# Both halves of a decoded FFN weight made in one product, by ScalarE for odd units and by GpSimd for even ones

## The chip, the cores and the metric

The kernel runs on the eight cores of one Trainium2 chip, the same program on each, with no exchange between them. Two cores share one of four sequences, and each computes the attention and FFN output of half of its query rows. The metric is the device time in microseconds (us) of the slowest core; lower is better. Three runs of the kernel before gave 256.94, 258.49 and 273.41 us, median 258.49. One execution was profiled: 257.43 us, in which the slowest core shows a span of 255.6 us from its first to its last instruction. The 1.8 us between the two lie around the program.

## The reference

A layer norm feeds two branches: causal attention with a linear bias by distance, and a gated FFN whose weights come as 4-bit codes with one 16-bit scale for every 128 of them. The output is `x + attention * silu(ffn)`.

```python
def _dequant_fp4(packed_i32, scales_f16, group_size):
    nib = w[:, :, None] >> shifts & jnp.uint32(15)
    vals = _FP4_LUT[nib.astype(jnp.int32)].reshape(out_f, in_p * 8)
    s_full = jnp.repeat(s, group_size, axis=1)
    return vals * s_full
...
gate, up = (gate_up[..., :I], gate_up[..., I:])      # I = 1408
h = jax.nn.silu(gate) * up
y = jnp.einsum('bsi,hi->bso', h, w_down)
...
x = x + s * g          # s = attention(layernorm(x)), g = silu(y / rms(y))
```

Per core 1024 tokens of 512 numbers come in (512 of them are its own queries), 16 heads of 32, 2816 rows of gate and up codes and 512 rows of down codes.

## The kernel before

**Two halves for every operand.** TensorE multiplies in 16 bit. Every 32-bit operand is split into a high half (its value rounded to 16 bit) and a low half (what is left), and each product takes three matmuls: high by high, high by low, low by high. ScalarE (ACT) usually makes the high half and VectorE (DVE) or GpSimd (POOL) the low one.

**Steps.** After a prologue (layer norm, transposed tokens, values, the first queries and keys) the program runs 66 steps. Steps 0 to 63 are 16 heads of 4 query tiles; their scores are 256, 1024, 512 and 768 columns wide, in this order. In step s TensorE (PE) does the scores of step s + 2 (L744), turns the probabilities of step s - 1 (L669, 128x128 fp32 pieces into two PSUM banks `pt`), multiplies those of step s - 2 by the values (L764), and then works off the pieces that `fill_plan` gave this step (L677): the projections of later queries and keys, gate and up tiles, and from step 48 the down product `y`. DVE adds the bias and takes the maximum of a score tile (`masked_max`, L1058); ACT takes the exponential (L871), later the high half of the turned probabilities (L847); DVE their low half (L1009). Only when it is read may PE fill a `pt` bank again. Each engine works strictly in the order in which its instructions are written.

**The weights' units.** The 4-bit codes come in 9 batches; a batch has 4 units (the last has 3), 35 in all, numbered d. A unit is 128 rows by 512 columns (256 for units 20 to 23). DVE turns a batch's codes into 8-bit floats in `code_bits` with six instructions (`decode`, L1032 to L1045). Then a unit takes three instructions on three engines:

- POOL multiplies the codes by their scales into a 32-bit buffer `staged` (`dec_scaled`, L577),
- ACT copies that to 16 bit, the high half (`dec_to_hi`, L881),
- DVE subtracts the high half from it, the low half (`dec_to_lo`, L1116).

`staged` has two places, so POOL may begin unit d only when DVE has finished unit d - 2. The halves lie in one of ROWS = 4 row tiles in `x_region`, from where a transposing DMA, issued by the queue of SyncE (SP, `turn_weights`, L514), brings them into `wgu_sb` (gate and up) or `wdn_sb` (down). PE waits for that DMA before the first matmul that uses the weights (`weights_ready`).

**Where the units stand.** Units 0 to 3 are made in the prologue, whose order on ACT and PE is the list `PROLOGUE`; gate tile 0 is PE's first piece in step 0 and needs all four. The others have steps of their own (`dec_at`): units 4 to 7 in steps 2 to 5, 8 to 15 in steps 8 to 15, 16 to 19 in 22 to 25, 20 to 23 in 29 to 32, 24 to 27 in 34 to 37, 28 to 31 in 39 to 42, 32 to 34 in 44 to 46. In its step ACT does, in this order: exponential of the step, high halves of the step before, readings of finished tiles, then the unit.

**SP's queue** also loads each head's queries and keys (`load_heads`, 4 DMAs L489 and 4 L496); in the prologue those of head 0 stand between the transposes of units 1 and 2. They wait for the high and low halves of the first query and key tiles (`qk`), made by ACT (`qk_out`, L859 and L866) and POOL (`qk_to_lo`, L565).

## Time and profile before

| what | us |
|---|---|
| median of 3 runs (lowest, highest) | 258.49 (256.94, 273.41) |
| the profiled execution | 257.43 |
| its span on the slowest core | 255.6 |
| PE busy | 239.0 (93%) |
| DVE busy | 207.5 (81%) |
| ACT busy | 166.6 (65%) |
| POOL busy | 108.2 (42%) |

A busy PE is not a PE at its peak, since matmuls overlap and their ends are modelled. A share of the whole span is an average over stages that have different limits, so the stages are read one by one. A stage is bounded by the engine that has no idle time in it while the others wait.

### The profile page before, as it was taken

To read this page: it belongs to the slowest core of one execution; us is meant where nothing else is said; L and a number is where in the kernel's file an instruction comes from. 1 tells how busy PE (TensorE), PEld (TensorE's weight loads), DVE (VectorE), ACT (ScalarE), POOL (GpSimd) and SP (SyncE) were. 2 spreads that over 40 slices of the span, in tenths; PEclk is the share of its full clock that TensorE was granted. 3 is DMA by queue.
4 is the path that set the end of the run, shared out by engine and by line. 5 is a ranking of instruction groups with operands and counts; after the bars stand their busy time and mean duration, and the time that the engine had idled before them with its cause. 6 is when DMAs were issued, how large, how long until landed. Compare 5 with 4: busy or idle time off the path is not lost.

```text
span 255.6 us, 5247 instructions; the slowest of 8 cores (253.1 to 255.6 us)
## 1 busy us (share of the span) xinstructions
PE 239.0 (93%) x1813; PEld 138.6 (54%) x1813; DVE 207.5 (81%) x448; ACT 166.6 (65%) x295; POOL 108.2 (42%) x122
## 2 busy tenths in 40 slices
PE   6889999599897988999999999999999999999993
PEld 2344444255563554566575655655666666666541
DVE  4669966658999999978989999999898668777245
ACT  2533565358897677867866896878676578678220
POOL 2016786105537362343540774626540340306683
PEclk9999999889999999999999999999999999999998
DMA  6998334426363636332463313574889320310004
GB/s 173 271 303 227 104 60 98 102 60 94 90 76 83 122 90 128 84 113 64 90 99 71 73 39 75 117 149 105 88 111 186 110 53 13 99 65 4 1 3 164
DMA packets 49803, 25.93 MB, mean 101 GB/s; under 512 B 38128, under 2 KB 44400, under 8 KB 49648
## 3 DMA queue, kind: packets, MB, share of 16 engines
q1 hardware_dynamic: 49776, 25.59, 45.8%
q8 instruction: 15, 0.25, 0.4%
q14 instruction: 12, 0.10, 0.1%
HBM read 9.58 MB, written 1.05 MB: 42 GB/s over the span
## 4 chain that ended last, share of the span: by engine, by line
PE 68%; DVE 16%; issue 6%; DMA 4%; ACT 3%; SPq 1%; DVEq 0%; ACTq 0%
PE work L677 40%; PE pt L669 12%; PE ops L764 5%; DVE pt_sb L1009 4%; PE longs L744 3%; DVE x_region L1116 3%; DMA h_region<-in_wqkv 3%; DVE scores_sb L1058 3%; PE longs L778 2%; PE shorts L744 2%; DMA wgu_sb<-x_region 1%; PE work L778 1%; PE shorts L778 1%; DVE code_bits L1040 1%; ACT tf L859 1%
## 5 line engine op out<-in xcount | busy, mean ns | idle before, releaser
L847 ACT ACTIVATE pt_sb<-pt 128x512 f16<-128x512 f32 (+1 forms) x96 | 46.9, 523 | 32.6 <-PE pt L669 32.2
L677 PE MATMUL work<-xT,wgu_sb 128*128 128x512 f16 x264 | 64.1, 384 | 2.7 <-DMA wgu_sb<-x_region 2.7
L1009 DVE SCALAR_TENSOR_TENSOR pt_sb<-pt,pt_sb 128x512 f16<-128x512 f32 (+1 forms) x96 | 54.6, 596 | 14.4 <-ACT pt_sb L847 14.1
L871 ACT ACTIVATE scores_sb<-scores_sb,mn 128x256 f32<-128x256 f32 (+1 forms) x64 | 53.1, 829 | 11.8 <-DVE mn L1058 11.4
L577 POOL TENSOR_TENSOR x_region<-code_bits,scales_f 128x512 f32<-128x512 fp8e5 (+1 forms) x35 | 36.6, 1052 | 28.5 <-DVE x_region L1116 25.1
L669 PE MATMUL pt<-ident,scores_sb 128*128 128x128 f32 x320 | 46.1, 274 | 0.9 <-DVE pt_sb L1009 0.6
L669 PEld LDWEIGHTS pt<-ident,scores_sb 128*128 128x128 f32 x320 | 37.1, 141 | 12.9 <-issue 5.3
L677 PEld LDWEIGHTS work<-xT,wgu_sb 128*128 128x128 f16 x264 | 24.2, 98 | 26.8 <-DVE vals L1074 3.1
L677 PE MATMUL work<-xT,wqkv_sb 128*128 128x512 f16 x144 | 34.2, 379 | 0.6 <-issue 0.6
L1058 DVE CUSTOM_DVE_ANT_0 scores_sb<-longs,dist 128x1024 f32<-128x1024 f32 (+1 forms) x32 | 34.6, 1082 | 0.0
L677 PE MATMUL work<-wqkv_sb,h_region 128*128 128x512 f16 x132 | 31.4, 379 | 0.0
L602 POOL TENSOR_TENSOR h_region<-th,h_region 128x512 f16<-128x512 f32 x11 | 13.0, 1183 | 43.2 <-ACT h_region L913 43.2
L764 PEld LDWEIGHTS ops<-vals,pt_sb 128*128 128x128 f16 x640 | 27.9, 97 | 4.6
L764 PE MATMUL ops<-vals,pt_sb 128*128 128x66 f16 x640 | 29.8, 193 | 0.0
L1116 DVE TENSOR_TENSOR x_region<-x_region 128x512 f16<-128x512 f32 (+1 forms) x35 | 27.6, 790 | 1.9 <-ACT x_region L881 1.9
L565 POOL TENSOR_TENSOR qk_nat<-tf,qk_nat 128x512 f16<-128x512 f32 x12 | 14.8, 1231 | 16.8 <-ACT qk_nat L866 16.8
L881 ACT CAST x_region<-x_region 128x512 f16<-128x512 f32 (+1 forms) x35 | 20.8, 594 | 0.9 <-POOL x_region L577 0.8
L677 PEld LDWEIGHTS work<-xT,wqkv_sb 128*128 128x128 f16 x144 | 13.3, 98 | 14.3 <-issue 0.8
L677 PE MATMUL work<-wqkv_sb,xT 128*128 128x512 f16 x84 | 18.9, 379 | 1.1 <-DVE xT L1007 1.1
L1058 DVE CUSTOM_DVE_ANT_0 scores_sb<-shorts,dist 128x256 f32<-128x256 f32 (+1 forms) x32 | 17.6, 548 | 2.9 <-PE shorts L744 2.9
L677 PEld LDWEIGHTS work<-wqkv_sb,h_region 128*128 128x128 f16 x132 | 12.0, 98 | 11.6
L744 PE MATMUL longs<-k,q 128*128 128x512 f16 x64 | 17.7, 359 | 0.3 <-DVE mn L1058 0.2
(79 smaller groups left out, 274.6 us busy)
## 6 DMA issues: line engine op xcount, KB each, us to landing
k<-qk_nat SPq DMA_DIRECT2D x64, 64.0 KB, 2.0
h_region<-in_wqkv SPq DMA_DIRECT2D x12, 256.0 KB, 8.4
q<-qk_nat SPq DMA_DIRECT2D x64, 32.0 KB, 1.8
x_region<-in_x SPq DMA_DIRECT2D x3, 512.0 KB, 9.4
x_region<-in_wo SPq DMA_DIRECT2D x1, 1024.0 KB, 7.4
x_region<-in_x SPq DMA_DIRECT2D x1, 1024.0 KB, 6.8
out<-x_region SPq DMA_DIRECT2D x4, 256.0 KB, 2.1
code_region<-in_gu_packed SPq DMA_DIRECT2D x1, 704.0 KB, 7.9
```

Source lines behind the costliest of these rows:

```text
L565: nc.gpsimd.tensor_tensor(qk_nat[:, buf, 1, cols], tf[:, i % 2, :], qk_nat[:, buf, 0, cols], ALU.subtract).then_inc(qk_lo, 1)
L577: nc.gpsimd.tensor_tensor(staged[:, d % 2, 0:dec_width(d)].rearrange("p (t n) -> p t n", n=P), made, scales, ALU.mult).then_inc(dec_made, 1)
L669: mm = nc.tensor.transpose(pt[u % 2][:, i * P:(i + 1) * P], source(i), ident[:, :])
L677: mm = nc.tensor.matmul(dst, *terms[i], start=(i == 0), stop=(i == n - 1))
L744: mm = nc.tensor.matmul(slots[s % 2][:, c:e], q4[:, h % 2, i * P:(i + 1) * P], k4[:, h % 2, c:e], start=True, stop=True)
L764: mm = nc.tensor.matmul(dst, pt_sb[:, place, c, b * P:(b + 1) * P], vals[:, t, h, :], start=(t == 0 and c == 0), stop=(t == 2 * i + 1 and ...
L847: nc.scalar.activation(dst, src, ACT.Copy, scale=scale).then_inc(unit_hi, 1)
L871: nc.scalar.activation(scores_of[n], scores_of[n], ACT.Exp, bias=mn[:, s % 4:s % 4 + 1], scale=-1.0).then_inc(exp_done, 1)
L881: nc.scalar.copy(dec_rows_of(d, 0), staged[:, d % 2, 0:dec_width(d)]).then_inc(dec_hi, 1)
L1009: nc.vector.scalar_tensor_tensor(out=dst, in0=src, scalar=scale, in1=hi, op0=ALU.mult, op1=ALU.subtract).then_inc(unit_lo, 1)
L1058: nc.vector.tensor_tensor_reduce(scores_of[n], slots[s % 2][:, 0:WIDTH[n]], dist[:, S - WIDTH[n]:S], -SLOPES[s // QT] / QK_SCALE ** 2, 3e3 ...
L1116: nc.vector.tensor_tensor(dec_rows_of(d, 1), staged[:, d % 2, 0:dec_width(d)], dec_rows_of(d, 0), ALU.subtract).then_inc(dec_lo[1], 1)
```

## The change

Each scale is cut to a shorter one (`cut_scales`: the two lowest bits of the 16-bit float are cleared), and what was cut off is kept as a second scale. Code times cut scale and code times rest are each exact in 16 bit, so the high half and the low half are two independent products of the same codes. One engine makes both halves of a unit, with no 32-bit buffer and no subtraction. Units with odd d are made by ACT in eight instructions of 128 columns each (four for the narrow ones), because its scale is one number per partition; units with even d by one POOL instruction of 1024 columns (512). There are 8 row tiles instead of 4. The schedule moves a little: units 12 to 15 now stand in steps 13 to 16, 24 to 27 in 35 to 38, 32 to 34 in 45 to 47, and some decodes one step later. In the prologue all four transposes are issued ahead of head 0's loads. The load of `wo` waits for the last units' transposes instead of their low halves.

```diff
-ROWS = 4
+ROWS = 8
...
-                ("qk", 0), ("x", 6), ("x", 7), ("dec", 0), ("v", 4), ("dec", 1), ("qk", 1), ("dec", 2), ("qk", 2),
-                ("v", 5), ("dec", 3), ("v", 6), ("v", 7)]
+                ("qk", 0), ("x", 6), ("x", 7), ("dec", 0), ("dec", 1), ("v", 4), ("dec", 2), ("dec", 3), ("qk", 1),
+                ("qk", 2), ("v", 5), ("v", 6), ("v", 7)]
...
-            bits_from[k] = max(bits_from[k - 1] + 4, dec_from[k - 2] + batches[k - 2][3], BITS_FROM)
+            bits_from[k] = max(bits_from[k - 1] + 4, dec_from[k - 2] + batches[k - 2][3] + (k < 5), BITS_FROM)
...
-    LO_BY_DVE = [True for d in range(DECS)]
+    MAKER = ['act' if d % 2 else 'pool' for d in range(DECS)]
...
-            turn_weights(0)
-            turn_weights(1)
+            for d in range(first_dec[1]):
+                turn_weights(d)
             load_heads(0)
-            turn_weights(2)
-            turn_weights(3)
             load_heads(1)
...
-            def dec_scaled(d):
-                nc.gpsimd.tensor_tensor(staged[:, d % 2, 0:dec_width(d)].rearrange("p (t n) -> p t n", n=P), made,
-                                        scales, ALU.mult).then_inc(dec_made, 1)
+            def make_dec(d):
+                dec_free(pool, d)
+                no = dec_width(d) // P
+                nc.gpsimd.tensor_tensor(
+                    dec_rows[d % ROWS][:, :, 0:dec_width(d)].rearrange("p c (t n) -> p c t n", n=P),
+                    dec_codes(d).unsqueeze(1).broadcast_to([P, 2, no, P]),
+                    dec_scales(d).unsqueeze(3).broadcast_to([P, 2, no, P]), ALU.mult).then_inc(dec_made["pool"], 1)
...
-            nc.gpsimd.tensor_scalar(scales_f32[:, :], scales_in[:, :], DEC_SCALE, None, ALU.mult).then_inc(scales_done, 1)
-            dec_scaled(0)
-            dec_scaled(1)
-            qk_to_lo(0)
-            dec_scaled(2)
-            qk_to_lo(1)
-            dec_scaled(3)
-            qk_to_lo(2)
+            pool.wait_ge(scales_short, 1)
+            nc.gpsimd.tensor_scalar(scales_f32[:, 0, :], scales_cut[:, :], DEC_SCALE, None,
+                                    ALU.mult).then_inc(scales_short, 1)
+            nc.gpsimd.tensor_tensor(scales_f32[:, 1, :], scales_in[:, :], scales_cut[:, :],
+                                    ALU.subtract).then_inc(scales_short, 1)
+            pool.wait_ge(scales_short, 3)
+            nc.gpsimd.tensor_scalar(scales_f32[:, 1, :], scales_f32[:, 1, :], DEC_SCALE, None,
+                                    ALU.mult).then_inc(scales_done, 1)
+            for d in range(first_dec[1]):
+                if MAKER[d] == "pool":
+                    make_dec(d)
+            for i in range(3):
+                qk_to_lo(i)
...
-            def dec_to_hi(d):
-                nc.scalar.copy(dec_rows_of(d, 0), staged[:, d % 2, 0:dec_width(d)]).then_inc(dec_hi, 1)
+            def make_dec(d):
+                dec_free(act, d)
+                for c in range(2):
+                    for n in range(dec_width(d) // P):
+                        mm = nc.scalar.activation(dec_rows_of(d, c)[:, n * P:(n + 1) * P], dec_codes(d)[:, n, :],
+                                                  ACT.Copy, scale=dec_scales(d)[:, c, n:n + 1])
+                mm.then_inc(dec_made["act"], 1)
...
-            def dec_to_lo(d):
-                dve.wait_ge(dec_hi, d + 1)
-                nc.vector.tensor_tensor(dec_rows_of(d, 1), staged[:, d % 2, 0:dec_width(d)], dec_rows_of(d, 0),
-                                        ALU.subtract).then_inc(dec_lo[1], 1)
+            def cut_scales():
+                dve.wait_ge(scales_loaded, 32)
+                nc.vector.tensor_scalar(scales_cut[:, :].bitcast(U32), scales_in[:, :].bitcast(U32), 0xFFFCFFFC, None,
+                                        ALU.bitwise_and).then_inc(scales_short, 1)
```

`dec_free` holds the waits of a maker: the batch's codes, the scales, and the transpose of unit d - 8 that frees the row tile. `cut_scales` is one short DVE instruction ahead of the first decode.

**ACT in the prologue**, from the turned tokens 6 and 7 (`xT`) to the first split of the second weight group (`wqkv_sb`). Before:

```order
L847 ACTIVATE xT<-pt 128x4x128 x2
L881 CAST x_region<-x_region 128x512
L892 ACTIVATE vals<-work 128x16x32
L881 CAST x_region<-x_region 128x512
L859 ACTIVATE tf<-work,colb,col 128x512
L866 CAST qk_nat<-tf 128x512
L881 CAST x_region<-x_region 128x512
L859 ACTIVATE tf<-work,colb,col 128x512
L866 CAST qk_nat<-tf 128x512
L892 ACTIVATE vals<-work 128x16x32
L840 ACTIVATE wqkv_sb<-h_region 128x4x128
L881 CAST x_region<-x_region 128x512
```

The same place in the changed kernel:

```order
L856 ACTIVATE xT<-pt 128x4x128 x2
L887 ACTIVATE x_region<-code_bits,scales_f 128x128 x8
L900 ACTIVATE vals<-work 128x16x32
L887 ACTIVATE x_region<-code_bits,scales_f 128x128 x8
L868 ACTIVATE tf<-work,colb,col 128x512
L875 CAST qk_nat<-tf 128x512
L868 ACTIVATE tf<-work,colb,col 128x512
L875 CAST qk_nat<-tf 128x512
L900 ACTIVATE vals<-work 128x16x32
L849 ACTIVATE wqkv_sb<-h_region 128x4x128
```

Four casts (units 0 to 3) have become two groups of eight (units 1 and 3), and both groups now stand ahead of the reading of query and key tile 1 (`tf`, `qk_nat`), ahead of which two casts stood.

**POOL in the prologue**, from the scales to the scaled value bias `bv_sb`. Before:

```order
L628 TENSOR_SCALAR scales_f<-scales_in 128x132
L577 TENSOR_TENSOR x_region<-code_bits,scales_f 128x512 x2
L565 TENSOR_TENSOR qk_nat<-tf,qk_nat 128x512
L577 TENSOR_TENSOR x_region<-code_bits,scales_f 128x512
L565 TENSOR_TENSOR qk_nat<-tf,qk_nat 128x512
L577 TENSOR_TENSOR x_region<-code_bits,scales_f 128x512
L565 TENSOR_TENSOR qk_nat<-tf,qk_nat 128x512
L637 TENSOR_SCALAR bv_sb<-bv_sb 128x512
```

In the changed kernel:

```order
L635 TENSOR_SCALAR scales_f<-scales_cut 128x132
L637 TENSOR_TENSOR scales_f<-scales_in,scales_cut 128x132
L640 TENSOR_SCALAR scales_f<-scales_f 128x132
L586 TENSOR_TENSOR x_region<-code_bits,scales_f 128x1024 x2
L580 TENSOR_TENSOR qk_nat<-tf,qk_nat 128x512 x3
L648 TENSOR_SCALAR bv_sb<-bv_sb 128x512
```

Two more instructions on the scales stand first; the units' products no longer alternate with the low halves of the query and key tiles, which all come after them.

**ACT in steps 8 to 10**, from the exponential of step 8 (256 columns). Before:

```order
L871 ACTIVATE scores_sb<-scores_sb,mn 128x256
L847 ACTIVATE pt_sb<-pt 128x512
L847 ACTIVATE pt_sb<-pt 128x256
L881 CAST x_region<-x_region 128x512
L840 ACTIVATE wqkv_sb<-h_region 128x4x128
L871 ACTIVATE scores_sb<-scores_sb,mn 128x1024
L847 ACTIVATE pt_sb<-pt 128x256
L913 CAST h_region<-th 128x512
L881 CAST x_region<-x_region 128x512
L840 ACTIVATE wqkv_sb<-h_region 128x4x128
L871 ACTIVATE scores_sb<-scores_sb,mn 128x512
```

In the changed kernel:

```order
L880 ACTIVATE scores_sb<-scores_sb,mn 128x256
L856 ACTIVATE pt_sb<-pt 128x512
L856 ACTIVATE pt_sb<-pt 128x256
L849 ACTIVATE wqkv_sb<-h_region 128x4x128
L880 ACTIVATE scores_sb<-scores_sb,mn 128x1024
L856 ACTIVATE pt_sb<-pt 128x256
L921 CAST h_region<-th 128x512
L887 ACTIVATE x_region<-code_bits,scales_f 128x128 x8
L849 ACTIVATE wqkv_sb<-h_region 128x4x128
L880 ACTIVATE scores_sb<-scores_sb,mn 128x512
```

The cast of the even unit (8) is gone, that of the odd one (9) is now eight instructions, and the next step's exponential stands behind them.

## Rows read from the trace of the kernel before

**Rows 1.** Stretches (start:end, us): busy of PE, PEld, DVE, ACT, POOL; PE clock, DMA.
```profile
57.70:105.35 47.65, 42.97 (x364) 25.17 (x362) 46.17 (x100) 37.84 (x67) 22.32 (x23) 1.00 0.54 98
105.35:147.79 42.44, 42.44 (x367) 26.82 (x367) 37.99 (x85) 32.37 (x59) 17.79 (x22) 1.00 0.38 82
147.79:160.17 12.38, 11.97 (x100) 6.97 (x99) 12.00 (x26) 9.97 (x18) 7.70 (x8) 1.00 0.29 64
160.17:193.95 33.78, 33.64 (x289) 20.81 (x290) 32.46 (x73) 26.55 (x47) 16.07 (x17) 1.00 0.72 114
```
**Rows 2.** PE at the loop's start (start, us): timeline; the chain, later; the stretch.
```profile
48.54 3.02 PE L677 MATMUL work<-xT,wgu_sb 128*128 128x512 f16 x8 [2.68 <-DMA wgu_sb<-x_region]
...
55.58 1.73 PE work L677 x8
...
48.54:52.60 4.06, 4.06 (x13) 1.74 (x13) 1.14 (x3) 1.15 (x1) 0.00 (x0) 0.58 0.35 86
```
**Rows 3.** Timeline of POOL and of DVE at the fourth unit of the prologue.
```profile
43.31 1.42 POOL L577 TENSOR_TENSOR x_region<-code_bits,scales_f 128x512 f32<-128x512 fp8e5 x1 [1.59 <-DVE code_bits L1045]
43.75 1.54 DVE L1116 TENSOR_TENSOR x_region<-x_region 128x512 f16<-128x512 f32 x1
```
**Rows 4.** Groups by line and shape: count, busy us, mean ns of one, idle before.
```profile
L1116 DVE TENSOR_TENSOR x_region<-x_region 128x512 f16<-128x512 f32 x31 | 24.8, 800 | 1.4 <-ACT x_region L881 1.4
L881 ACT CAST x_region<-x_region 128x512 f16<-128x512 f32 x31 | 19.2, 619 | 0.8 <-POOL x_region L577 0.8
L881 ACT CAST x_region<-x_region 128x256 f16<-128x256 f32 x4 | 1.6, 401 | 0.1
L840 ACT ACTIVATE wo_sb<-x_region 128x512 f16<-128x512 f32 x4 | 2.5, 631 | 0.0
L926 ACT ACTIVATE x_region<-th,rr_out 128x512 f32<-128x512 f32 x4 | 2.9, 726 | 0.8 <-DVE th L1100 0.8
L577 POOL TENSOR_TENSOR x_region<-code_bits,scales_f 128x512 f32<-128x512 fp8e5 x31 | 33.9, 1097 | 28.5 <-DVE x_region L1116 25.1 <-DVE code_bits L1045 3.4
L565 POOL TENSOR_TENSOR qk_nat<-tf,qk_nat 128x512 f16<-128x512 f32 x12 | 14.8, 1231 | 16.8 <-ACT qk_nat L866 16.8
L628 POOL TENSOR_SCALAR scales_f<-scales_in 128x132 f32<-128x132 f16 x1 | 0.8, 841 | 0.0
L1033 DVE TENSOR_SCALAR code_bits<-code_region 128x256 uint32<-128x256 uint32 x7 | 2.9, 417 | 0.0
```
**Rows 5.** Timeline of ACT: two instructions in a row.
```profile
74.21 0.62 ACT L881 CAST x_region<-x_region 128x512 f16<-128x512 f32 x1
74.72 0.64 ACT L840 ACTIVATE wqkv_sb<-h_region 128x512 f16<-128x512 f32 x1
```
**Rows 6.** Prologue timeline of SP's loads; on the page, their landing (the last number).
```profile
37.91 2.51 SPq L489 DMA_DIRECT2D q<-qk_nat  x4
40.47 2.49 SPq L496 DMA_DIRECT2D k<-qk_nat  x4
...
k<-qk_nat SPq DMA_DIRECT2D x64, 64.0 KB, 2.0
```
**Rows 7.** Stretches, busy time of ACT's casts L881 alone, with their count.
```profile
57.70:105.35 47.65, 6.81 (x11) 1.00 0.54 98
160.17:193.95 33.78, 4.95 (x8) 1.00 0.72 114
```
**Rows 8.** Timeline of ACT in steps 23 and 24, and PE's next transposes.
```profile
121.62 0.62 ACT L881 CAST x_region<-x_region 128x512 f16<-128x512 f32 x1
122.14 0.51 ACT L871 ACTIVATE scores_sb<-scores_sb,mn 128x256 f32<-128x256 f32 x1
123.47 0.87 ACT L847 ACTIVATE pt_sb<-pt 128x512 f16<-128x512 f32 x2 [0.83 <-PE pt L669]
...
125.72 0.38 PE L669 MATMUL pt<-ident,scores_sb 128*128 128x128 f32 x2
```
**Rows 9.** One line of DVE's decode: shortest, median and longest ns.
```profile
L1033 DVE TENSOR_SCALAR code_bits<-code_region x9: 247/286/1187, 28.6 to 166.3; 128x256 uint32<-128x256 uint32 x7, 128x128 uint32<-128x128 uint32 x1, 128x192 uint32<-128x192 uint32 x1
```

More of the change, by code:

```diff
@@ L424, in dec_rows_of, with made, dec_in, dec_codes @@
             return dec_rows[d % ROWS][:, c, 0:dec_width(d)]
-        def lo_made(d):
-            return dec_lo[LO_BY_DVE[d]], sum(LO_BY_DVE[e] == LO_BY_DVE[d] for e in range(d + 1))
+        def made(d):
+            return dec_made[MAKER[d]], MAKER[:d + 1].count(MAKER[d])
         def turned_count(d):
             return 16 * sum(1 + (dec_width(e) < 4 * P) for e in range(d % ROWS, d + 1, ROWS))
-        def dec_blocks(d):
+        def dec_in(d):
+            return dec_turned[d % ROWS], turned_count(d)
+        def dec_codes(d):
             k = batch_of[d]
@@ L438, in dec_blocks, with dec_scales, dec_free @@
             _, _, no, ng = batches[k]
-            made = code_bits[:, k % 2, 0:no * ng, :, :].bitcast(F8).rearrange("p (t g) q b -> p g t (q b)", g=ng)[:, g, :, 0:256:2]
+            return code_bits[:, k % 2, 0:no * ng, :, :].bitcast(F8).rearrange(
+                "p (t g) q b -> p g t (q b)", g=ng)[:, g, :, 0:256:2]
+        def dec_scales(d):
+            k = batch_of[d]
             at = scale_at[k]
-            scales = scales_f32[:, at:at + no * ng].rearrange("p (t g) -> p g t", g=ng)[:, g, :]
-            return made, scales.unsqueeze(2).broadcast_to([P, no, P])
+            _, _, no, ng = batches[k]
+            return scales_f32[:, :, at:at + no * ng].rearrange("p c (t g) -> p g c t", g=ng)[:, d - first_dec[k], :, :]
+        def dec_free(engine, d):
+            engine.wait_ge(codes, batch_of[d] + 1)
+            engine.wait_ge(scales_done, 1)
+            if d >= ROWS:
+                engine.wait_ge(*dec_in(d - ROWS))
+            else:
+                engine.wait_ge(unit_full, unit["x", d] + 1)
         block = ctx.enter_context(nc.Block())
@@ L506, in turn_weights @@
                     sp.wait_ge(work_full, number["qk", 3 * GROUPS - 1] + 1)
-                sp.wait_ge(*lo_made(d))
+                sp.wait_ge(*made(d))
                 if kind == "gu" and no < 4:
@@ L531, in _ @@
                     if h == HEADS - 2:
-                        sp.wait_ge(dec_lo[0], LO_BY_DVE.count(False))
-                        sp.wait_ge(dec_lo[1], LO_BY_DVE.count(True))
+                        for d in range(DECS - ROWS // 2, DECS):
+                            sp.wait_ge(*dec_in(d))
                         sp.dma_start(wo_in, wo).then_inc(wo_loaded, 16)
@@ L566, in qk_to_lo @@
                                         ALU.subtract).then_inc(qk_lo, 1)
-            def dec_scaled(d):
-                pool.wait_ge(codes, batch_of[d] + 1)
-                if d == 0:
-                    pool.wait_ge(scales_done, 1)
-                    pool.wait_ge(unit_full, unit["x", 5] + 1)
-                if d >= 2:
-                    pool.wait_ge(*lo_made(d - 2))
-                made, scales = dec_blocks(d)
-                nc.gpsimd.tensor_tensor(staged[:, d % 2, 0:dec_width(d)].rearrange("p (t n) -> p t n", n=P), made,
-                                        scales, ALU.mult).then_inc(dec_made, 1)
-            def dec_to_lo(d):
-                pool.wait_ge(dec_hi, d + 1)
-                nc.gpsimd.tensor_tensor(dec_rows_of(d, 1), staged[:, d % 2, 0:dec_width(d)], dec_rows_of(d, 0),
-                                        ALU.subtract).then_inc(dec_lo[0], 1)
+            def make_dec(d):
[5 more added lines that the diff above has]
+                    dec_scales(d).unsqueeze(3).broadcast_to([P, 2, no, P]), ALU.mult).then_inc(dec_made["pool"], 1)
             def head_out(h):
@@ L638, in _ @@
             for s in range(LAST + 1):
-                if s - 1 in dec_at and not LO_BY_DVE[dec_at[s - 1]]:
-                    dec_to_lo(dec_at[s - 1])
-                if s + 1 in dec_at:
-                    dec_scaled(dec_at[s + 1])
                 for kind, i in ENDED[s]:
@@ L649, in _ @@
                     nc.gpsimd.tensor_scalar(bo_sb, bo_sb, V_SCALE * W_SCALE, None, ALU.mult).then_inc(bias_done, 1)
+                if s + 1 in dec_at and MAKER[dec_at[s + 1]] == "pool":
+                    make_dec(dec_at[s + 1])
                 if s in (LAST - 3, LAST - 2):
@@ L961, in _ @@
                     out_to_hi(OUT_STEP[s])
-                if s in dec_at:
-                    dec_to_hi(dec_at[s])
+                if s in dec_at and MAKER[dec_at[s]] == "act":
+                    make_dec(dec_at[s])
                 if s == LAST:
@@ L1026, in decode @@
                 if k >= 2:
-                    dve.wait_ge(dec_made, first_dec[k - 1])
+                    for maker in sorted(set(MAKER)):
+                        if maker in MAKER[:first_dec[k - 1]]:
+                            dve.wait_ge(dec_made[maker], MAKER[:first_dec[k - 1]].count(maker))
                 words = words.rearrange("p t (g w) -> p t g w", w=16)
@@ L1193, in _ @@
                     out_to_lo(OUT_STEP[s])
-                if s in dec_at and LO_BY_DVE[dec_at[s]]:
-                    dec_to_lo(dec_at[s])
                 if s == LAST:
```

25 lines of the change are left out of this document (8 added, 17 removed).

## The prediction

> **What bounds the kernel now.** I read the stretches first [rows 1]. Their bounds are the starts of PE's transposes at steps 2, 17, 32, 36 and 48, so the first holds 15 steps, the second 15, the third 4, the fourth 12. In the second PE is busy in all of its 42.44 us: there PE sets the pace, 2.83 us a step, and nothing taken from DVE can help. In the first DVE is busy for 46.17 of 47.65 us while PE idles 4.7 us: DVE sets the pace, and at PE's 2.83 us a step the 15 steps would take 42.4. The third is like the first (DVE 12.00 of 12.38, PE idle 0.41); four steps at 2.83 are 11.3. In the fourth both are full, PE idle only 0.14. After step 48 no unit is made, so I leave the rest as it is.
>
> Then the loop's start. PE stands 2.68 us before gate tile 0, until the last transposing DMA of units 0 to 3 has landed [rows 2]. That DMA was late because the fourth unit's low half took DVE 1.54 us where the mean is 0.80, beside a POOL instruction that began at 43.31 and ended at 44.73 [rows 3, 4]. After the wait the granted clock is 0.58 of full speed over 4.06 us, so mostly at 1.2 and not 2.4 GHz; PE had idled just before. Eight matmuls take 3.02 us there and 1.73 later [rows 2].
>
> So before a gain can show, work must leave DVE in steps 2 to 16 and 32 to 35, or the weights of the first gate must come earlier. The question is what takes DVE's place.
>
> **The change, part by part.**
>
> *DVE* loses 35 subtractions, 31 of 800 ns and 4 short ones [rows 4]. In the first stretch 12 go, 12 x 0.80 = 9.6 us: DVE is left with 36.6 us of work in 47.65 and no longer sets the pace. It gains one short instruction on 132 columns in the prologue.
>
> *POOL* loses 35 products of 1097 ns and gets 18 of twice the columns, about 2.1 us each (two of them half as long) [rows 4]. Its total stays within 2 us of before, and it works in less than half of every stretch [rows 1]. Its units have several steps until PE uses them, so I cost it at nothing in the loop; without that cover an even unit would cost its extra 1 us.
>
> *ACT* loses 35 casts and gets 17 groups of eight (two of them of four). No ACT instruction of 128 columns with a scale per partition is in the trace, so I build its price. A cast lasts 619 ns for 512 columns and 401 for 256 [rows 4], so 0.85 ns a column, and 292 for 128. A scale taken from memory adds about 95 (726 against 631, same shapes) [rows 4]: 387. In a row the next begins 0.51 us after one of 0.62 [rows 5], an overlap of 0.11. So a block costs 0.28 us and a unit 8 x 0.28 = 2.25 us, against 0.51 for the cast. Bounds: 0.18 a block if the scale is free (1.45 a unit), 0.387 if blocks don't overlap (3.1). I take 2.25, because both effects are in rows of ACT.
>
> In the first stretch ACT is busy 37.84 us with 11 casts [rows 1, 7]. Without them (11 x 0.51 = 5.6) and with 6 odd units (5 to 15) it has 37.84 - 5.6 + 13.5 = 45.7 us of work. That is more than PE's 42.4: **ACT takes DVE's place**, and 9.6 us less on DVE buys at most 47.65 - 45.7 = 1.9 us. Some of ACT's waiting will stay, for an odd unit delays the next exponential and the next evictions of `pt`, which PE waits for; I take 0.5 us. Gain here: **1.4** (with the bounds: 37.84 - 5.6 + 8.7 = 40.9, so PE rules and the gain is about 4.5; or 50.8 and a loss of 3.2).
>
> In the second stretch ACT has 10 us of room, 32.37 of 42.44 [rows 1], and holds units 16 to 22. I set an odd unit into the timeline [rows 8]: unit 17 starts at 121.62 and ends at 123.9 instead of 122.13. The exponential behind it ends at 124.3, in time for PE's transposes at 125.72. The evictions of 123.47 move to 124.4, so DVE has their low halves 0.9 us later, some 0.25 us after PE wants them. Two full odd units and one or two narrow ones: **0.5 lost**.
>
> The third stretch gets the time of steps at PE's pace, 12.38 - 11.3: gain **1.0**.
>
> In the fourth ACT is busy 26.55 us with 8 casts [rows 1, 7]. With 5 odd units (25 to 33) it gets 26.55 - 4.1 + 11.25 = 33.7 of 33.78 us. ACT is then as full as PE, with no reserve, and PE had nothing to win here. The odd units now stand in even steps, ahead of the wide exponentials (1024 and 768 columns), so a unit delays PE by more than 0.25; I take 0.35 each, **1.7 lost** (bounds: 0 if ACT keeps 4 us of room, 4.2 if it has 38.0 us of work).
>
> *The loop's start.* POOL scales three times instead of once (0.84 us each [rows 4]), so I let units 0 to 3 start at about 31.8 instead of 30.65. POOL then makes units 0 and 2, ACT 1 and 3, by about 37; the four transposes go out ahead of head 0's loads and land by 41, well before PE needs them. The wait of 2.68 us goes, and with it the lower clock: 3.02 - 1.73 = 1.3 us more [rows 2]. What is late next is head 0's queries and keys. ACT reads key tile 1 only after units 1 and 3 (31.8 + 2.3, the values' 0.5, 2.3, then 1.4 for its two instructions: 38.4). POOL's low half takes 1.2 us more [rows 4], so the queries' loads start near 39.7, where they started at 37.91 [rows 6]. Eight issues of 0.62 us and the landing of 2.0 us [rows 6] then end at 46.7 instead of 45.0, and I let the first scores start 1.6 us later than now. Gain 2.68 + 1.3 - 1.6 = **2.4** (bounds 0, if the loads take all of it, and 4.0, if they are hidden).
>
> *Costed at nothing:* the eight row tiles (a unit waits for a transpose eight units back), the moved steps (weights come more than four steps ahead of their use), `wo` loaded some 3 us later (it is read ten us after it lands).
>
> **Sum:** 257.43 - 2.4 - 1.4 + 0.5 - 1.0 + 1.7 = 254.8 us, made against the profiled execution, which lies 1.1 under the median of the runs shown.
>
> **A rule that speaks against it.** Rows 3 show a DVE subtraction that lasted until 0.56 us after POOL's instruction had ended [rows 3], and the shortest, median and longest of one decode instruction are 247, 286 and 1187 ns [rows 9]. So some DVE work waits for whatever POOL is doing, and POOL's instructions become twice as long. The Trainium skill ("SBUF — State Buffer", section "Who interferes with whom") says that VectorE and GpSimd share one pair of ports as an exclusive lock, held for the whole instruction, against VectorE operations with two inputs in SBUF or in a two-port mode. By that rule, with which the trace agrees (1.54 us beside a POOL instruction that ended at 44.73), the decode would wait longer at each meeting.
>
> **The rivals.**
>
> *ACT gives way, all of DVE's relief is paid.* If a block costs 0.18, ACT stays under PE everywhere. The first stretch gains 4.5, the second and fourth lose nothing, the third stretch and the start gain 1.0 and 2.4 as forecast: 249.5. For it: ACT has waits of its own in every stretch. Against: both terms of the price are in the rows.
>
> *ACT becomes the bound, slower.* If blocks don't overlap, 3.1 us a unit: first stretch +3.2, fourth +4.2, second +1.0, third -1.0, start -2.4: 262.4. It decides from about 2.75 us a unit (0.34 a block), where the sum reaches zero. [...]
>
> *The start gains nothing.* If head 0's loads or the two units ahead of ACT's key tile take what the weights give, the rest of the sum is -0.2: 257.2.
>
> *POOL's longer instructions hold up DVE.* The decode's 42 full-sized instructions now lose about 0.13 us each (mean 417 against the median 286 [rows 4, 9]), 5.5 us in all. Twice as long a holder doubles that; if all of it reached PE, 254.8 + 5.5 = 260.3. Against: DVE has 9.6 us more room in the first stretch.
>
> **How the numbers follow.** My forecast, ACT in DVE's place with a small net gain (253 to 257): 0.47. All relief paid: 0.19. ACT the bound: 0.13. Start without gain: 0.12. POOL's lock: 0.09. A measurement of this kernel can tell about 2% (5.1 us) from no change. Faster by over 2% (under 252.3) holds the second case and a little of the first: 0.23. Slower by over 2% (over 262.6) holds half of the third and a rest: 0.10. Within 2%: 0.67. The range leaves out most of the two outer cases: 250.0 to 261.0; the likeliest case alone spans 253 to 257.
>
> **What would show it.** In the changed profile: ACT's blocks start about 0.28 us apart; ACT is busy over 95% in the first stretch and in steps 36 to 47, DVE clearly less than now; gate tile 0 follows the first scores without a wait and the granted clock stays at full speed there, while the first scores start after 46; PE's waits in the loop name evictions or exponentials, not DVE's maximum. I am wrong if blocks are well under 0.25 or over 0.34 us apart, if PE still waits for units 0 to 3, or if DVE's decode instructions last 2 us.

## The result and the profile after

| | before | after |
|---|---|---|
| median of 4 runs each, us | 258.01 | 263.87 |
| ratio, 95% interval | | 1.023 [1.018, 1.028] |
| the profiled execution, us | 257.43 | 262.71 |
| its span on the slowest core, us | 255.6 | 260.9 |
| DVE busy, us | 207.5 | 186.0 |
| ACT busy, us | 166.6 | 183.6 |
| POOL busy, us | 108.2 | 102.8 |

The kernel became 5.9 us slower and lies above the range (250 to 261); the chance given to slower by over 2% was 0.10. One of the four runs before (273.41 us) is left out of the ratio, and of four of the experiments below (new start, all units by GpSimd in halves and in quarters, odd units over two steps) only some cores' stretches are read, because half of the chip's cores kept a lower clock throughout in these runs.

The same stretches as in [rows 1], with the same bounds, in the changed kernel; columns as there. The bounds are the starts of PE's transposes of the probabilities of steps 2, 17, 32, 36 and 48. By the program's count PE makes these one step later, so here and below a step's time runs from the transposes of its own probabilities to those of the next step's:

```profile
53.82:104.77 50.95, 43.09 (x364) 25.25 (x362) 38.72 (x83) 44.44 (x102) 20.70 (x18) 1.00 0.47 87
104.77:148.57 43.80, 43.20 (x365) 26.67 (x366) 33.36 (x81) 35.72 (x75) 16.65 (x19) 1.00 0.40 85
148.57:159.99 11.42, 11.42 (x99) 7.21 (x99) 9.29 (x25) 9.21 (x21) 4.54 (x5) 1.00 0.37 80
159.99:198.88 38.89, 35.81 (x292) 21.65 (x290) 28.13 (x62) 31.75 (x75) 16.43 (x15) 0.96 0.47 93
```

Step 2 begins 3.9 us earlier than before (53.82 against 57.70). Steps 2 to 48 then take 145.06 us instead of 136.25: 3.3 more in the first stretch, 1.4 in the second, 1.0 less in the third, 5.1 more in the fourth. This is the slowest core; core 0 takes 143.64 us and the other six 145.1 to 145.3, and the last section says where core 0's 1.5 us come from. In the first and the fourth no engine is full: PE idles 7.9 and 3.1 us, ACT 6.5 and 7.1.

The loop's start, which answers to [rows 2] (PE's timeline, and the stretch around it):

```profile
45.47 0.28 PE L753 MATMUL shorts<-k,q 128*128 128x256 f16 x1 [0.22 <-DMA k<-qk_nat]
...
46.02 1.89 PE L686 MATMUL work<-xT,wgu_sb 128*128 128x512 f16 x8
```

The gate tile follows the scores without a wait, and its eight matmuls take 1.89 us instead of 3.02. The granted clock is 1.00 from 45.40 to 49.50.

What PE waited for in the loop, of the kernel before and then of the changed one (engine, line waited for: us in total, times, longest):

```profile
PE shorts L744 <- DVE mn L1058: 3.9, 4, 1.6
...
PE longs L744 <- DVE mn L1058: 0.2, 1, 0.2
```
```profile
PE longs L753 <- DVE mn L1069: 6.6, 4, 2.1
PE pt L678 <- DVE pt_sb L1018: 3.6, 8, 1.0
...
PE shorts L753 <- DVE mn L1069: 0.4, 1, 0.4
```

`longs` are the wide scores (1024 or 768 columns), `shorts` the narrow ones. Before, PE waited 3.9 us in all for narrow maxima and practically never for a wide one; now four waits for wide ones cost 6.6 us. The groups of the new units (count, busy us, mean ns of one):

```profile
L887 ACT ACTIVATE x_region<-code_bits,scales_f 128x128 f16<-128x128 fp8e5 x128 | 39.2, 393 | 0.0
L586 POOL TENSOR_TENSOR x_region<-code_bits,scales_f 128x1024 f16<-128x1024 fp8e5 x16 | 31.1, 1948 | 1.3 <-DVE code_bits L1056 1.2
```

Two of the four waits, behind the decodes of steps 7 and 9, in the timeline of DVE, POOL and PE (start, duration; the first two rows and 71.16 are one half of a decode):

```profile
69.67 0.28 DVE L1043 TENSOR_SCALAR raised<-code_region 128x256 uint32<-128x256 uint32 x1
69.87 1.26 DVE L1044 TENSOR_SCALAR code_bits<-code_region 128x256 uint32<-128x256 uint32 x1
...
70.94 1.96 POOL L586 TENSOR_TENSOR x_region<-code_bits,scales_f 128x1024 f16<-128x1024 fp8e5 x1
71.16 2.02 DVE L1051 SCALAR_TENSOR_TENSOR code_bits<-raised,code_bits 128x256 uint32<-128x256 uint32 x1
73.10 1.21 DVE L1069 CUSTOM_DVE_ANT_0 scores_sb<-longs,dist 128x1024 f32<-128x1024 f32 x1
...
74.38 0.50 PE L753 MATMUL longs<-k,q 128*128 128x512 f16 x2 [1.72 <-DVE mn L1069]
...
79.14 2.09 POOL L586 TENSOR_TENSOR x_region<-code_bits,scales_f 128x1024 f16<-128x1024 fp8e5 x1
79.50 2.02 DVE L1056 TENSOR_SCALAR code_bits<-code_bits 128x512 uint32<-128x512 uint32 x1
81.44 0.94 DVE L1069 CUSTOM_DVE_ANT_0 scores_sb<-longs,dist 128x768 f32<-128x768 f32 x1
...
82.45 0.60 PE L753 MATMUL longs<-k,q 128*128 128x512 f16 x2 [2.05 <-DVE mn L1069]
```

Two things meet here. A decode instruction whose median is 0.43 us lasts 2.02 and ends 0.3 us after the POOL instruction beside it (73.18 after 70.94 + 1.96 = 72.90; 81.52 after 79.14 + 2.09 = 81.23). And what stands right behind the decode on DVE is the maximum of a wide score tile. The decodes of batches 3, 4, 5, 6 and 8 stood in even steps before (6, 8, 12, 14, 16, 18, 28, 30, 38, 40) and stand in odd ones now, by the schedule's added `(k < 5)`. DVE's order in step s is: maximum of step s + 1, low halves, readings, decode. So a decode in an even step stands ahead of a narrow maximum (256 or 512 columns), one in an odd step ahead of a wide one. An odd step need not cost: batch 7 stands in steps 33 and 35 in both kernels, no POOL instruction falls on its decode in the changed one (0.28 to 0.43 us each), and that is the stretch that gained.

### The profile page after: what moved, and what is told of

The parts are those of the page before. It is cut to its first block, busy times and chain, and to the rows that moved or that the text cites. A ratio compares the mean times of both kernels' runs of the same rounds, so it can differ in the third digit from the quotient of the medians.

```text
span 260.9 us, 5261 instructions; the slowest of 8 cores (259.1 to 260.9 us)
## 1 busy us (share of the span) xinstructions
PE 240.8 (92%) x1813; PEld 138.9 (53%) x1813; DVE 186.0 (71%) x414; ACT 183.6 (70%) x388; POOL 102.8 (39%) x107
## 4 chain that ended last, share of the span: by engine, by line
PE 62%; ACT 16%; DVE 7%; issue 7%; DMA 4%; SPq 3%; DVEq 0%; ACTq 0%
PE work L686 36%; PE pt L678 11%; ACT x_region L887 6%; PE ops L773 5%; PE longs L753 3%; DMA h_region<-in_wqkv 3%; ACT scores_sb L880 3%; ACT pt_sb L856 3%; PE longs L787 2%; ACT tf L868 2%; DVE scores_sb L1069 2%; PE shorts L753 1%; DVE pt_sb L1018 1%; PE work L787 1%; PE shorts L787 1%
## 5 line engine op out<-in xcount | busy, mean ns | idle before, releaser
L1018 DVE SCALAR_TENSOR_TENSOR pt_sb<-pt,pt_sb 128x512 f16<-128x512 f32 (+1 forms) x96 | 54.7, 598 | 42.8 <-ACT pt_sb L856 42.4
L856 ACT ACTIVATE pt_sb<-pt 128x512 f16<-128x512 f32 (+1 forms) x96 | 47.0, 520 | 28.3 <-PE pt L678 27.6
L678 PE MATMUL pt<-ident,scores_sb 128*128 128x128 f32 x320 | 47.5, 277 | 4.4 <-DVE pt_sb L1018 3.6
L887 ACT ACTIVATE x_region<-code_bits,scales_f 128x128 f16<-128x128 fp8e5 x128 | 39.2, 393 | 0.0
L586 POOL TENSOR_TENSOR x_region<-code_bits,scales_f 128x1024 f16<-128x1024 fp8e5 (+1 forms) x18 | 33.2, 1849 | 1.3 <-DVE code_bits L1056 1.2
L580 POOL TENSOR_TENSOR qk_nat<-tf,qk_nat 128x512 f16<-128x512 f32 x12 | 14.1, 1174 | 34.1 <-ACT qk_nat L875 34.1
L596 POOL TENSOR_TENSOR xo<-ored,rsum 128x128 f32<-128x128 f32 x16 | 7.1, 446 | 22.8 <-DVE ored L1078 22.7
```

The costliest lines, as they stand in the source:

```text
L580: nc.gpsimd.tensor_tensor(qk_nat[:, buf, 1, cols], tf[:, i % 2, :], qk_nat[:, buf, 0, cols], ALU.subtract).then_inc(qk_lo, 1)
L586: nc.gpsimd.tensor_tensor(dec_rows[d % ROWS][:, :, 0:dec_width(d)].rearrange("p c (t n) -> p c t n", n=P), dec_codes(d).unsqueeze(1).broad ...
L678: mm = nc.tensor.transpose(pt[u % 2][:, i * P:(i + 1) * P], source(i), ident[:, :])
L856: nc.scalar.activation(dst, src, ACT.Copy, scale=scale).then_inc(unit_hi, 1)
L887: mm = nc.scalar.activation(dec_rows_of(d, c)[:, n * P:(n + 1) * P], dec_codes(d)[:, n, :], ACT.Copy, scale=dec_scales(d)[:, c, n:n + 1])
L1018: nc.vector.scalar_tensor_tensor(out=dst, in0=src, scalar=scale, in1=hi, op0=ALU.mult, op1=ALU.subtract).then_inc(unit_lo, 1)
```

## The experiments

Times are medians (the kernel before, run beside all but the four just named, 257.4 to 257.9); "loop" is steps 2 to 48 in the profiled execution (before 136.25, changed 145.06).

**One cause at a time, by leaving work out.** First ScalarE's units, cut from unit 8 on to one block, then GpSimd's, to 128 columns, then both.

```diff
-                for c in range(2):
-                    for n in range(dec_width(d) // P):
+                for c in range(1 if d >= ROWS else 2):
+                    for n in range(1 if d >= ROWS else dec_width(d) // P):
```

> From unit 8 on ScalarE makes one block of 128 columns of an odd unit instead of eight (four for the narrow ones); the rest of the row is left out. Theory A (ScalarE is full and its late exponentials and evictions hold TensorE): nearly all of what the loop lost from step 8 on comes back, 263.9 - 11 = about 253. Theory L (GpSimd's two-microsecond products hold VectorE's decode ahead of a maximum): only the waits at steps 15, 31 and 38 to 39 go, some 4.6 us, and TensorE still waits some 2 us for the maximum of step 9, 11 or 43: about 259.

Measured 257.06 us, 1.000 [0.997, 1.002]: 6.8 less than the changed kernel's 263.87. Loop 138.3 on five cores, 139.8 on three.

```diff
+                if d >= ROWS:
+                    nc.gpsimd.tensor_tensor(
+                        dec_rows[d % ROWS][:, 0, 0:P], dec_codes(d)[:, 0, :],
+                        dec_scales(d)[:, 0, 0:1].broadcast_to([P, P]), ALU.mult).then_inc(dec_made["pool"], 1)
+                    return
```

> From unit 8 on GpSimd makes 128 columns of an even unit instead of 1024; the rest is left out. Theory L: the three holds of VectorE near 71, 79 and 176 us go and with them TensorE's three waits and the lower clock after the third, 263.9 - 8.6 = about 255. Theory A: within 1.5 us of 263.9.

Measured 257.51 us, 1.000 [0.996, 1.003]: 6.4 less. Loop 139.42. Here no core's clock fell in the loop, so at least some 1.5 of the 6.4 us is the lower clock that the last section describes.

> Both of the runs before in one kernel, so from unit 8 on neither engine has work on the units. Both theories: TensorE sets the pace after step 8, 263.9 - 13 = about 251. If it is more than 254, something else than these two costs of the units holds the loop.

Measured 250.34 us, 0.974 [0.968, 0.980]; loop 132.66. The two cuts add up: each theory held a part, and neither was enough. Both cuts were made in the shifted schedule, and the runs without the shift below give each less.

**GpSimd's length, with the whole computation.** Each even unit as two instructions of 512 columns.

```diff
-                nc.gpsimd.tensor_tensor(
...
+                for c in range(2):
+                    mm = nc.gpsimd.tensor_tensor(
+                        dec_rows[d % ROWS][:, c, 0:dec_width(d)].rearrange("p (t n) -> p t n", n=P), dec_codes(d),
+                        dec_scales(d)[:, c, :].unsqueeze(2).broadcast_to([P, no, P]), ALU.mult)
+                mm.then_inc(dec_made["pool"], 1)
```

> The whole computation; every even unit is made by two GpSimd instructions of 512 columns instead of one of 1024. Theory L: VectorE is held for at most 1.05 us instead of 2, so about half of the 8.6 us comes back, 259 to 260. Theory A: no change, 263 to 264.5.

Measured 260.76 us, 1.012 [1.009, 1.015]: 3.1 less than the changed kernel, half of what cutting the instruction gave. The last instruction of the decode (shortest/median/longest ns) in the changed kernel, with halves, and with 128 columns:

```profile
L1056 DVE TENSOR_SCALAR code_bits<-code_bits x9: 293/427/2017, 29.9 to 178.0; 128x512 uint32<-128x512 uint32 x7, 128x256 uint32<-128x256 uint32 x1, 128x384 uint32<-128x384 uint32 x1
```
```profile
L1057 DVE TENSOR_SCALAR code_bits<-code_bits x9: 295/427/1154, 30.5 to 176.5; 128x512 uint32<-128x512 uint32 x7, 128x256 uint32<-128x256 uint32 x1, 128x384 uint32<-128x384 uint32 x1
```
```profile
L1061 DVE TENSOR_SCALAR code_bits<-code_bits x9: 295/426/505, 31.8 to 175.6; 128x512 uint32<-128x512 uint32 x7, 128x256 uint32<-128x256 uint32 x1, 128x384 uint32<-128x384 uint32 x1
```

The median stays, the longest follows GpSimd's instruction. (In the changed kernel seven of eight cores also lost some 1.5 us to the lower clock, with halves one core of eight.)

**ScalarE's units in two pieces.** Four blocks in the unit's step, four in the next; once with GpSimd's units whole, once cut to 128 columns.

```diff
...
-                if s in dec_at and MAKER[dec_at[s]] == "act":
-                    make_dec(dec_at[s])
+                for part in range(2):
+                    if s - part in dec_at and MAKER[dec_at[s - part]] == "act":
+                        make_dec(dec_at[s - part], (part,))
```

> As the changed kernel, but ScalarE makes the first four blocks of an odd unit in its step and the other four in the next step, so that no more than about 1.2 us stands ahead of an exponential. ScalarE's work is the same and nothing is left out. If what costs is 2.4 us in one piece ahead of the exponentials and evictions, most of the 6.8 us of ScalarE's share comes back: 258.5 to 260.5. If what costs is ScalarE's total work, 263 to 264.5.

Loop 140.9 on three of the four cores read, 2.8 less than core 0 of the changed kernel (143.64); in both the clock was low in step 8.

> GpSimd makes 128 columns instead of 1024 from unit 8 on (the rest of those units is left out), so that its instructions hold up nobody, and ScalarE makes each odd unit as four blocks in one step and four in the next, all of its work done. With GpSimd short and the odd units whole the time was 257.5 us, with both short 250.3. If the 2.4 us in one piece cost the difference, 251.5 to 254 us; if ScalarE's total work did, 257 to 258 us.

Measured 254.98 us, 0.989 [0.986, 0.992], loop 136.5: 2.5 us less than with whole odd units (257.51), where leaving nearly all of ScalarE's work out gave 7.2. Neither theory holds alone: a third of the cost is the piece in one place, the rest stays with the work.

**The start alone.** Units 0 to 3 in the new way, the order of `PROLOGUE` and of SP as in the change; units 4 to 34 staged, cast and subtracted as before.

```diff
-            turn_weights(0)
-            turn_weights(1)
+            for d in range(first_dec[1]):
+                turn_weights(d)
             load_heads(0)
-            turn_weights(2)
-            turn_weights(3)
...
-                    dec_to_hi(i)
+                    if i % 2:
+                        make_dec(i)
```

> Units 0 to 3 alone are made in the new way (ScalarE and GpSimd, before head 0's loads are issued); units 4 to 34 are staged, cast and subtracted as in the kernel before. In the changed kernel the transposes of step 2 begin 3.9 us earlier than before. If that gain belongs to the start alone and the loop then runs at its old pace, 257.5 - 3.9 = 253.6 us (253 to 254.5). If head 0's loads or the first stretch take it back, 256.5 to 257.5.

> The new start with the old loop once more, timed on a chip where both dies keep their clock: 257.6 - 4.1 = 253.5 us if the gain of the start stays whole to the end.

The second gave 255.48 us, 0.991 [0.988, 0.994], where 253.5 was expected. The loop takes 136.24 us, as before to a hundredth: the start doesn't touch it. The gain in time is 2.3 us (0.9% of 257.4), less than the 3.9 of the two profiled cores, because step 2 begins at 55.05 to 57.70 on the eight cores before and at 52.72 to 55.27 here, and the slowest core counts.

**All units by GpSimd.** Units 1 and 3 stay with ScalarE; the others as two instructions of 512 columns, then as four of 256.

```diff
-    MAKER = ['act' if d % 2 else 'pool' for d in range(DECS)]
+    MAKER = ['act' if d in (1, 3) else 'pool' for d in range(DECS)]
```

> ScalarE makes units 1 and 3 only; GpSimd makes all others, each in two instructions of 512 columns. Nothing is left out. With both causes away the time was 250.3 us. If ScalarE's units were the only cost that matters in the loop, 250 to 251.5. If GpSimd's instructions hold up VectorE (about 1 us at each meeting, twice as many meetings as with the even units alone), 252 to 256; I take 253.5.

> As with all loop units on GpSimd, but each unit in four instructions of 256 columns (the narrow ones in two). Nothing is left out. If a GpSimd instruction holds VectorE until it ends, the hold shrinks to about 0.55 us and the time falls by 1 to 2 us against two instructions of 512 columns. If the length of one instruction doesn't matter, the same time within 0.5 us, or more by what GpSimd's extra starts cost.

On the cores read the loop takes 140.0 us with halves (141.3 and 141.5 on two of the four, whose clock fell in step 10) and 135.8 with quarters, 4.2 less for the same work in shorter instructions (more than the 1 to 2 expected). What is left with quarters sits mostly in steps 9, 31, 39 and 41 (5.11, 4.22, 4.42 and 3.68 us against 3.42, 2.95, 2.95 and 3.31 before): all steps with a decode.

**Units 16 on as before.** Units 4 to 15 by GpSimd in quarters, the rest staged again.

> Units 1 and 3 by ScalarE, 0, 2 and 4 to 15 by GpSimd in four instructions of 256 columns each, units 16 to 34 staged, cast and subtracted as before. Nothing is left out; six row tiles instead of eight. By the stretches of the runs so far: the start as in the changed kernel (-4.1), the first stretch as with GpSimd's quarters (45.2 against 47.65 us), the others as before: 257.6 - 4.1 - 2.4 = 251.1 us. If GpSimd's double work in the first stretch makes weights late, 252 to 254.

Measured 254.08 us, 0.988 [0.986, 0.990]; expected 251.1. The first stretch came out at 45.21 us as foretold, but steps 17 to 31 took 43.26 and steps 36 to 47 35.88, although the code there differs from the kernel before only in the steps of the batches and in six row tiles for four. That pointed to the shift.

**The shift of the batches.** Added to the new start alone; taken from the version just told; taken from the changed kernel, as the only edit:

```diff
-            bits_from[k] = max(bits_from[k - 1] + 4, dec_from[k - 2] + batches[k - 2][3] + (k < 5), BITS_FROM)
+            bits_from[k] = max(bits_from[k - 1] + 4, dec_from[k - 2] + batches[k - 2][3], BITS_FROM)
```

> The new start and the old loop, with the changed kernel's rule for the batches (k < 5 one step later) added: nothing else. In the run with units 16 on as before, steps 17 to 48 took 2.4 us more than in the kernel before, and the steps of the batches are what differs there. If the shift costs by itself, the loop's steps 2 to 48 take 137 to 139 us instead of 136.2 and the time is 256.5 to 258; if it doesn't, 255 us as with the new start alone.

Measured 258.65 us, 1.003 [1.000, 1.006], loop 140.63 on the slowest core: 4.4 us more in the loop than with the new start alone, 3.2 in the time, in a kernel that has no GpSimd product of 1024 columns and no ScalarE unit in the loop. On five of the eight cores the loop takes 139.3 to 139.4, 3.1 more; on the other three the clock also fell in step 10. What PE waited for there:

```profile
PE longs L781 <- DVE mn L1104: 5.3, 6, 1.9
PE shorts L781 <- DVE mn L1104: 1.3, 2, 1.0
```

The waits have gone over from narrow maxima (3.9 us) to wide ones.

> The run with units 16 on as before, without the one-step shift of the batches. Nothing is left out. If the shift was what took the first stretch's gain back, steps 2 to 48 take 136.2 - 2.4 = 133.8 us and the time is 252 us; if it wasn't, 254 us again.

Measured 252.17 us, 0.978 [0.972, 0.983], loop 133.20.

> The changed kernel without the one-step shift of the batches, all else as it is. If the shift is a third cause beside ScalarE's units and GpSimd's long instructions, 260.5 to 262.5 us; if the two explain the loss, 263 to 265, or more, since VectorE's decode then waits for the units of the batch before it.

Measured 254.91 us, 0.989 [0.986, 0.993], loop 136.62: **9.0 us less than the changed kernel, for one step's shift**. My expectation had allowed 1.5 to 3.5. On no core does the clock fall in the loop, so at least some 1.5 of the 9.0 us is the lower clock. Its stretches, and its waits:

```profile
54.83:101.25 46.42, 42.31 (x363) 25.45 (x362) 39.15 (x88) 44.82 (x103) 20.49 (x18) 1.00 0.61 102
101.25:144.33 43.08, 42.75 (x368) 26.79 (x367) 34.28 (x80) 34.72 (x73) 16.65 (x19) 1.00 0.42 82
144.33:156.81 12.48, 11.72 (x100) 6.98 (x99) 9.64 (x23) 11.13 (x25) 6.79 (x6) 1.00 0.34 73
156.81:191.45 34.64, 33.71 (x290) 20.98 (x291) 27.04 (x64) 30.51 (x71) 14.55 (x14) 1.00 0.59 108
```
```profile
PE shorts L753 <- DVE mn L1069: 2.2, 3, 1.4
...
PE longs L753 <- DVE mn L1069: 0.6, 1, 0.6
```

The waits for the wide maxima are nearly gone (0.6 us). The decode of the same codes as at 69.67 and 79.50 above, with POOL's unit 8 and PE's wide scores, in its timeline:

```profile
68.37 0.28 DVE L1043 TENSOR_SCALAR raised<-code_region 128x256 uint32<-128x256 uint32 x1
68.57 0.29 DVE L1044 TENSOR_SCALAR code_bits<-code_region 128x256 uint32<-128x256 uint32 x1
68.89 0.43 DVE L1051 SCALAR_TENSOR_TENSOR code_bits<-raised,code_bits 128x256 uint32<-128x256 uint32 x1
69.23 0.42 DVE L1069 CUSTOM_DVE_ANT_0 scores_sb<-shorts,dist 128x256 f32<-128x256 f32 x1
...
71.96 1.91 POOL L586 TENSOR_TENSOR x_region<-code_bits,scales_f 128x1024 f16<-128x1024 fp8e5 x1
72.21 1.02 DVE L1018 SCALAR_TENSOR_TENSOR pt_sb<-pt,pt_sb 128x512 f16<-128x512 f32 x2 [0.21 <-ACT pt_sb L856]
...
73.51 0.49 PE L753 MATMUL longs<-k,q 128*128 128x512 f16 x2
...
75.13 0.43 DVE L1056 TENSOR_SCALAR code_bits<-code_bits 128x512 uint32<-128x512 uint32 x1
75.47 0.68 DVE L1069 CUSTOM_DVE_ANT_0 scores_sb<-shorts,dist 128x512 f32<-128x512 f32 x1
```

The decode now ends ahead of a narrow maximum (`shorts`), and its two parts lie on either side of POOL's instruction, which still takes 1.91 us but meets low halves of `pt` instead. Elsewhere POOL holds the decode as long as in the changed kernel, but ahead of a narrow maximum (batch 4, step 12):

```profile
86.62 1.95 POOL L586 TENSOR_TENSOR x_region<-code_bits,scales_f 128x1024 f16<-128x1024 fp8e5 x1
86.73 2.00 DVE L1044 TENSOR_SCALAR code_bits<-code_region 128x256 uint32<-128x256 uint32 x1
...
89.10 0.68 DVE L1069 CUSTOM_DVE_ANT_0 scores_sb<-shorts,dist 128x512 f32<-128x512 f32 x1
...
89.94 0.27 PE L753 MATMUL shorts<-k,q 128*128 128x256 f16 x1 [1.44 <-DVE mn L1069]
```

PE waits for that one too. In all it waits 2.8 us for maxima here and 7.0 in the changed kernel.

The shift moves decodes and, for batches 3, 6 and 8, their units as well. In steps 2 to 9 only the decode of batch 3 has moved (from steps 6 and 8 to 7 and 9), and no unit has. These steps take 29.3 us on all eight cores of the changed kernel and 25.2 without the shift: 4.1 us by the place of that decode alone. In the pair with staged units it is 27.6 against 25.7.

**The two other causes, without the shift.**

> The changed kernel without the one-step shift, and ScalarE making one block of each odd unit from unit 8 on (the rest of those units is left out). With the shift, the same cut took 6.8 us off. If ScalarE's units cost that much wherever the batches stand, 254.9 - 6.8 = 248 us; if they cost it mostly because of the shift, 252.5 to 254.5.

Measured 251.13 us, 0.976 [0.973, 0.980], loop 132.75: 3.8 us less than the unshifted kernel (6.8 with the shift).

> The changed kernel without the one-step shift, and GpSimd making 128 columns instead of 1024 from unit 8 on (the rest of those units is left out). With the shift the same cut took 6.4 us off. If GpSimd's long instructions cost that much wherever the batches stand, 248.5 us; if only where the decode stands ahead of a wide maximum, 253 to 255.

Measured 252.62 us, 0.982 [0.979, 0.985], loop 134.77: 2.3 less (6.4 with the shift).

> GpSimd makes all units but 1 and 3, each in four instructions of 256 columns, and the batches are not shifted. Nothing is left out. With the shift, steps 2 to 48 took 135.8 us. If the shift takes its toll here too, 132.5 to 134 us in these steps and 251 to 252.5 us in all, as good as or better than with units 16 on as before; if not, 254 to 255.

Measured 250.05 us, 0.971 [0.968, 0.974], nothing left out: faster than the kernel before and than the changed one, a little better than expected. Its loop (steps 2 to 48):

```profile
55.10:187.21 132.11, 128.79 (x1116) 80.46 (x1114) 111.99 (x251) 91.15 (x157) 96.13 (x149) 1.00 0.50 97
```

PE idles 3.3 of 132.1 us there, DVE 20, ACT 41.

## Why the prediction was wrong

**The step that failed** is the one "costed at nothing: the moved steps (weights come more than four steps ahead of their use)". That looked at when a unit's weights are needed, and not at what stands behind the moved decode on DVE. One step later means ahead of a wide maximum instead of a narrow one. For ACT the forecast did ask that question (odd units ahead of the wide exponentials), for DVE it did not. Without the shift the changed kernel takes 254.91 us; with it 263.87. In the old loop the same shift costs 3.1 us of the loop (4.4 on the slowest core, with the lower clock). In the new one it costs 8.4 (145.06 - 136.62; 6.9 on core 0, where the lower clock adds nothing), since POOL's instructions of 1.95 us then fall on those decodes. A second term fails beside it: POOL's units were put "at nothing in the loop", but even without the shift the time falls by 2.3 us when they are cut. The shift, ScalarE's units and POOL's units are conditions of the same waits, so their single effects (9.0, 6.8 and 6.4) may not be summed: with both others cut, the shifted loop is as short (132.66) as the unshifted one with ScalarE's cut alone (132.75). That the decode is what counts is shown for steps 2 to 9, where no unit has moved (4.1 us); for the later steps it is read from the rows, where the late maxima follow behind it. Why a delayed narrow maximum costs less was not tried; that it is done in 0.42 to 0.68 us, a wide one in 0.94 to 1.22, would fit.

**DVE set the pace, ACT takes its place** [rows 1, 7]. Without the shift the first stretch shows it: ACT is busy in 44.82 of 46.42 us (97%), and the gain is 1.2 us where 1.4 was forecast. The second stretch loses 0.6 (forecast 0.5) and the fourth 0.9 (forecast 1.7); there ACT is not full, 30.51 of 34.64, so the mark of "over 95%" fails. ACT is not all that holds the first stretch: with ScalarE's units cut from unit 8 on it still takes 45.57 us, 0.8 less, where PE's pace would give 42.4; what holds the rest was not tried. The third gains nothing (12.48 against 12.38) where 1.0 was forecast. With the shift the third gains its 1.0, and the first and fourth lose 3.3 and 5.1, with ACT at 87% and 82%: neither a full engine nor the forecast's mechanism, but waits. That the version without the shift comes to 254.91 us, beside the 254.8 of the forecast, is in part luck: its third stretch lacks the 1.0 us and its fourth loses 0.8 less than forecast. PE's waits were to name evictions and not DVE's maximum, and the decode was not to last 2 us; both marks say wrong.

**A block of 0.28 us, a unit of 2.25** [rows 4, 5]: nearly. Two rows of ACT in the changed kernel:

```profile
101.23 2.44 ACT L887 ACTIVATE x_region<-code_bits,scales_f 128x128 f16<-128x128 fp8e5 x8
103.58 1.13 ACT L880 ACTIVATE scores_sb<-scores_sb,mn 128x1024 f32<-128x1024 f32 x1
```

The last block ends 2.44 us after the first begins and one lasts 0.393 (the mean above), so they start (2.44 - 0.393) / 7 = 0.29 us apart, and the next instruction begins after 2.35 us.

**The start: the right cause, the size mis-set.** The wait and the low clock went, as forecast. But head 0's loads start later by less than assumed: keys at 41.48 instead of 40.47 [rows 6], and the first scores at 45.47, where 46.7 was forecast. In the profiled cores the gain is 3.9 instead of 2.4; in the time, by the run with the start alone, 2.3; that this lies so near the forecast is luck.

**The rivals.** "POOL's longer instructions hold up DVE" is true as a mechanism. The argument against it, 9.6 us more room on DVE in the first stretch, missed that a hold costs by its place, not by DVE's sum: DVE idles 12 us in that stretch and PE still waits. The Trainium skill ("SBUF — State Buffer", section "Who interferes with whom") says that an instruction of one of the two holds the shared ports to its end; the trace agrees, with 2017, 1154 and 505 ns for the longest run of the decode's last instruction beside GpSimd's 1024, 512 and 128 columns. "ACT becomes the bound, slower" gave a time nearest to the measured one (262.4), but by blocks 0.39 us apart, which are 0.29: a near time by a cause that isn't there. "The start gains nothing" is out. "All relief paid" (249.5) would have needed a cheap block; the unshifted version with all units by GpSimd in quarters comes to 250.05.

## What to carry to other kernels

A step moved in a schedule is costed by what stands behind it on its own engine, at its new place, and not only by when its result is needed; where steps alternate in size, one step later can be the worse half of them. A longer instruction on an engine that shares something is costed where it falls on a chain, not by the other engine's idle sum. And when several edits come together, undo the smallest one too: here a term of a few characters cost three times what all the rest gained (9.0 us against 3.0).

## What the runs showed that was not expected

**A stop that lowers the clock, and one that doesn't.** At step 42 of the changed kernel PE had waited 2.09 us for a maximum; the clock and the same eight matmuls as in 1.89 us elsewhere:

```profile
181.92 2.51 PE L686 MATMUL work<-xT,wgu_sb 128*128 128x512 f16 x8
```
```profile
179.00:184.00 5.00, 4.55 (x29) 2.70 (x30) 3.98 (x9) 1.93 (x3) 0.00 (x0) 0.66 0.82 157
```

The granted clock was 0.66 of 2.4 GHz over these 5 us (some of it at 1.2), and the step took 4.34 us instead of 2.89 before. After the wait of 2.05 us at 82.45 the clock stayed at 1.00 on this core. Every core of the changed kernel has one such drop in the loop: five in step 42, two in step 10, behind the wait that this core passed at full clock, and core 0 in step 8, where the next wait takes up the loss (loop 143.64). In its three other runs (263.83 to 263.94 us) the slowest core shows a mean clock of 0.984 where the profiled one has 0.993, so the drop may well come twice there. With GpSimd's halves one core of eight had a drop (loop 143.22), the other seven not (141.6 to 141.8): some waits cost 1.5 us more than their length, and not on every core.

**Beside the same POOL instruction, some DVE work is not held at all.** At 72.21 above, two low halves of `pt` (one input in PSUM) take 1.02 us beside POOL's 1.91, the same as without it (1.01 at 74.24 in the changed kernel).
